# A state-space block after linear attention: subtractions behind the roots, row sums spread, and a product moved from VectorE to ScalarE

**Trace summary.** One profiled execution on the slowest core, in us unless ns is written; L12 is line 12 of the kernel. 1 busy time (PEld: TensorE's weight loads), 2 busy tenths in 40 slices (PEclk: granted clock), 3 DMA queues, 4 the chain that ended last, 5 costly groups with the idle time before them and its releaser, 6 DMA issues.

```text
span 376.2 us, 4175 instructions; the slowest of 8 cores (364.0 to 376.2 us)
## 1 busy us (share of the span) xinstructions
PE 314.5 (84%) x1486; PEld 232.0 (62%) x1486; DVE 322.0 (86%) x331; ACT 185.0 (49%) x348; POOL 233.9 (62%) x135
## 2 busy tenths in 40 slices
PE   6999998599989998877877858958949939929896
PEld 2888888444887535365565647647737727727652
DVE  6679964996669449998999999998999999999996
ACT  3623857242045252555775654585585445443420
POOL 3294447511000033688798998988989879879760
PEclk9988888768868866885985996996997987988999
DMA  7999998800000078770000000000000000000003
GB/s 210 321 338 208 339 341 250 283 0 0 3 0 2 10 230 262 217 293 1 0 2 0 0 1 2 0 0 2 0 0 3 0 0 2 0 1 2 0 0 113
DMA packets 6342, 32.31 MB, mean 86 GB/s; under 512 B 721, under 2 KB 849, under 8 KB 4274
## 3 DMA queue, kind: packets, MB, share of 16 engines
q1 hardware_dynamic: 6176, 31.92, 27.0%
q10 hardware_dynamic: 146, 0.13, 0.1%
HBM read 30.93 MB, written 1.11 MB: 85 GB/s over the span
## 4 chain that ended last, share of the span: by engine, by line
PE 48%; DVE 24%; issue 14%; DMA 5%; ACT 5%; POOL 2%; SPq 1%; DVEq 0%; POOLq 0%; ACTq 0%
DVE arena L972 13%; PE bankA L414 5%; PE bankA L520 5%; DVE arena L921 5%; PE bankB L370 5%; PE bankA L329 4%; PE bankB L535 4%; DMA arena<-bc_d 4%; PE bankB L455 3%; PE bankB L438 2%; PE bankB L329 2%; PE bankA L323 2%; PE bankB L507 2%; PE bankA L470 2%; PE bankB L359 1%
## 5 line engine op out<-in xcount | busy, mean ns | idle before, releaser
L1074 POOL TENSOR_TENSOR arena<-arena 128x1024 f32<-128x1024 f32 x63 | 151.2, 2401 | 36.6 <-DVE arena L972 36.6
L972 DVE TENSOR_TENSOR_SCAN arena<-bankA,arena 128x1024 f32<-128x1024 f32 x48 | 109.3, 2280 | 0.2
L715 ACT ACTIVATE bankA<-arena,neg_a 128x511 f32<-128x511 f32 x96 | 62.1, 680 | 69.2 <-DVE arena L972 66.8
L535 PEld LDWEIGHTS bankB<-ident,arena 128*128 128x128 f32 x496 | 61.7, 151 | 18.0 <-issue 9.4
L535 PE MATMUL bankB<-ident,arena 128*128 128x128 f32 x496 | 68.3, 288 | 4.9 <-ACT arena L726 4.6
L520 PE MATMUL bankA<-arena 128*128 128x128 f32 x256 | 46.2, 355 | 28.3 <-DVE arena L972 18.1
L520 PEld LDWEIGHTS bankA<-arena 128*128 128x128 f32 x256 | 43.3, 262 | 38.5 <-issue 22.3
L921 DVE TENSOR_TENSOR arena<-bankB,arena 128x1024 f32<-128x1024 f32 x47 | 56.8, 1208 | 1.5 <-DMA arena<-bc_d 0.6
L972 DVE TENSOR_TENSOR_SCAN arena<-decay,bankA 128x1024 f32<-128x1024 f32 x16 | 36.5, 2280 | 7.2 <-issue 7.2
L768 DVE SCALAR_TENSOR_TENSOR arena<-arena 128x1024 f32<-128x1024 f32 x20 | 29.9, 1529 | 2.5 <-issue 2.5
L455 PE MATMUL bankB<-arena,w_inz 128*128 128x512 f32 x64 | 31.7, 625 | 0.0
(11 more groups left out here) (159 smaller groups left out, 506.4 us busy)
## 6 DMA issues: line engine op xcount, KB each, us to landing
arena<-bc_d SPq DMA_DIRECT2D x14, 512.0 KB, 15.3
arena<-in_w_emb SPq DMA_DIRECT2D x4, 1024.0 KB, 20.7
arena<-in_w_ada SPq DMA_DIRECT2D x4, 1024.0 KB, 31.3
w_inx<-in_w_inx SPq DMA_DIRECT2D x1, 2048.0 KB, 16.3
arena<-in_w_gate SPq DMA_DIRECT2D x1, 2048.0 KB, 11.0
w_inz<-in_w_inz SPq DMA_DIRECT2D x1, 2048.0 KB, 16.4
arena<-in_w_out SPq DMA_DIRECT2D x1, 2048.0 KB, 9.4
arena<-in_x SPq DMA_DIRECT2D x4, 256.0 KB, 4.2
```

What stands on the lines that cost most here:

```text
L535: mm = pe.matmul(ybank[:, t * P:(t + 1) * P], work[u % WR][:, n, t * P:(t + 1) * P], ident[:, :], is_transpose=True, start=(k == 0 and n = ...
L715: e = act.activation(decay_of[:, n, 1:T], dt[:, c % DTS, 1:T], ACT.Exp, scale=neg_a[:, s:s + 1])
L972: dve.tensor_tensor_scan(flat(work[u % WR]), flat(decay_of), flat(put_in), 0.0, ALU.mult, ALU.add).then_inc(S["scanned"], 1)
L1074: pool.tensor_tensor(work[u % WR], work[u % WR], c_bc[:, NU * k:NU * (k + 1), :], ALU.mult).then_inc(S["hc_done"], 1)
```

**Old kernel.**

| what | value |
|---|---|
| median of 3 runs | 380.44 us (378.84 to 381.59) |
| the profiled execution's own time | 377.96 us |
| its span, slowest core (all: 364.0 to 376.2) | 376.2 us |
| busy: PE, DVE, ACT, POOL | 84%, 86%, 49%, 62% |
| chain that ended last: PE, DVE, issue, DMA, ACT, POOL | 48%, 24%, 14%, 5%, 5%, 2% |
| granted TensorE clock, cores 0 to 7 | 0.841, 0.837, 0.898, 0.920, 0.838, 0.847, 0.911, 0.906 |

**Task.**

```python
# first layer: attention linear in the length, 8 heads
xn = ln(x, ln_w, ln_b)
q = softmax((xn @ Wq + bq) by heads, axis=-1)
k = softmax((xn @ Wk + bk + mask) by heads, axis=time)
v = (xn @ Wv + bv) * mask
y = q @ (k^T v)
scale, shift = split(silu(c) @ W_emb + b_emb)
x = x + silu(ln(y, ln2_w, ln2_b) * (1 + scale) + shift) @ W_out + b_out
# second layer: selective scan, 1024 channels x 16 states
shift, scale, gate = split(silu(c) @ ada_w^T + ada_b)
xn = ln(x, ln_g, ln_b) * (1 + scale) + shift
x_in, z = split(xn @ in_proj^T)
u = silu(causal_conv4(x_in) + conv_b)
dt_r, B, C = split(u @ x_proj^T)
dt = softplus(dt_r @ dt_proj^T + dt_b);  A = -exp(A_log)
h[t] = h[t-1] * exp(dt[t] * A) + (dt[t] * u[t]) * B[t]      # per channel and state
y[t] = sum over states of h[t] * C[t] + u[t] * D
x = x + gate * ((y * silu(z)) @ out_proj^T)
```

**Patch.** On GpSimd the four subtractions of in_proj's weights go behind the four inverse roots of the attention's normalisation, and the diagonals of B go behind the first dt * u, the second of them behind the first product with C. On VectorE the row sums of w_ada are done at other places (two during the normalisation's end, two after the first residual add), and the four row sums of the gate, which were behind residual adds, follow the convolutions of tiles 3 to 6. The product `make_dtu`, which VectorE wrote to PSUM for each tile, is gone: ScalarE copies `dtu_sb`, GpSimd's (for tile 0 VectorE's) product in SBUF, to PSUM (`spread_dtu`), and ScalarE also copies the gate out of PSUM. On TensorE one `late_o` goes behind the last but one `reduce`.

```diff
@@ -246,10 +246,10 @@
 
         FIRST_Z_AT, FIRST_D_AT = (1, 3), 2
         P_BEHIND = [[], [], [], [], [], [0], [1, 2], [3, 4, 5, 6, 7]]
-        GATE_BEHIND = [[0, 1], [], [], [2, 3]]
+        GATE_BEHIND = [[], [], [], [0], [1], [2], [3], []]
         gate_in = [S["wgate_in"]] * 2
         EMB_BEFORE_K = 4
-        ADA_BEHIND_V, ADA_BEHIND_Y = [[], [0], [1], [2]], [3, 4, 5, 6, 7]
+        ADA_BEHIND_V, ADA_BEHIND_Y, ADA_BEHIND_X = [[], [0], [1], [2, 3]], [4, 5], [6, 7]
         block = ctx.enter_context(nc.Block())
 
         @block.sync
@@ -575,9 +575,9 @@
 
             reduce(LAST - 2)
             turn_last()
-            for t in (0, 1):
-                late_o(t, MIDDLE)
+            late_o(0, MIDDLE)
             reduce(LAST - 1)
+            late_o(1, MIDDLE)
             pe.wait_ge(S["bx_done"], dve_products(LAST))
             late_o(2, MIDDLE)
             late_o(3, MIDDLE)
@@ -655,6 +655,13 @@
                     conv_silu(j - 1)
             conv_silu(CT - 1)
 
+            def spread_dtu(c):
+
+                act.wait_ge(S["dtu_copied"], c + 1)
+                if c:
+                    act.wait_ge(S["bx_done"], c * ND)
+                act.activation(dtu, dtu_sb, ACT.Identity).then_inc(S["dtu_done"], 1)
+
             def evacuate(name, out):
                 act.wait_ge(*is_filled(name))
                 src = bank_of(name)[0:out.shape[0], :]
@@ -670,7 +677,6 @@
                     act.activation(sp[c % 2], bank_of(name), ACT.Abs, bias=column("dt_b", c)).then_inc(S["dt_abs"], 1)
                 elif part == 1:
                     if c >= DTS:
-                        act.wait_ge(S["dtu_done"], c - DTS + 1)
                         act.wait_ge(S["dtu_copied"], c - DTS + 1)
                         act.wait_ge(S["a_ready"], (c - DTS + 1) * UN)
                     act.activation(dt[:, c % DTS, :], bank_of(name), ACT.Relu, bias=column("dt_b", c)).then_inc(is_evacuated(name)[0], 1)
@@ -716,6 +722,12 @@
                     e.then_inc(S["a_ready"], 1)
                     if u == 0:
                         evacuate("T0", dtuT[:, 0, :])
+                        act.wait_ge(S["gate_mm"], 1)
+                        act.activation(gate_bc, gate_bank, ACT.Identity).then_inc(S["gate_sb"], 1)
+                        act.wait_ge(S["gate_sb"], 1)
+                        spread_dtu(0)
+                    if k == UN - 1 and c < CT - 1:
+                        spread_dtu(c + 1)
                     if u in FIRST_Z_AT:
                         j = FIRST_Z_AT.index(u)
                         evacuate(f"Z{j}", sz[:, j, :])
@@ -856,9 +868,6 @@
             for m in ADA_BEHIND_Y:
                 matvec(adav, w_ada, m, ada_in, S["ada_done"])
 
-            dve.wait_ge(S["ada_done"], 2 * DT)
-            columns(adav, adav[:, DT:], adav[:, 0:DT], scale1, shift1, "b_ada", "g1", "b1", 1)
-
             def xmT_parts(half):
                 for m in range(DT):
                     dve.wait_ge(S["xmT_done"], DT * half + m + 1)
@@ -876,12 +885,13 @@
                 if t % 2:
                     normalise(2, xh, x_sb, t - 1, S["xh_done"])
                     normalise(2, xh, x_sb, t, S["xh_done"])
-                for m in GATE_BEHIND[t]:
-                    matvec(gatev, w_gate, m, gate_in, S["gate_col"])
+                if t == 0:
+                    for m in ADA_BEHIND_X:
+                        matvec(adav, w_ada, m, ada_in, S["ada_done"])
+                    dve.wait_ge(S["ada_done"], 2 * DT)
+                    columns(adav, adav[:, DT:], adav[:, 0:DT], scale1, shift1, "b_ada", "g1", "b1", 1)
                 if t == 2:
                     xmT_parts(0)
-            dve.wait_ge(S["gate_col"], DT)
-            dve.tensor_tensor(gatev[:, :], gatev[:, :], cols[:, col["b_gate"]:col["b_gate"] + DT], ALU.add).then_inc(S["gate_done"], 1)
             xmT_parts(1)
 
             for j in range(CT):
@@ -891,17 +901,13 @@
                     dve.scalar_tensor_tensor(u[:, s:T], bankA[:, j % 4, 0:T - s], column("conv_w", 4 * j + 3 - s), u[:, s:T],
                                              ALU.mult, ALU.add).then_inc(S["conv_tap"], 1)
                     dve.wait_ge(S["conv_tap"], 3 * j + s)
+                for m in GATE_BEHIND[j]:
+                    matvec(gatev, w_gate, m, gate_in, S["gate_col"])
+            dve.wait_ge(S["gate_col"], DT)
+            dve.tensor_tensor(gatev[:, :], gatev[:, :], cols[:, col["b_gate"]:col["b_gate"] + DT], ALU.add).then_inc(S["gate_done"], 1)
             dve.wait_ge(*is_filled("P"))
             dve.tensor_copy(xd[0:XP, :], bank_of("P")[0:XP, :]).then_inc(is_evacuated("P")[0], 1)
 
-
-            def make_dtu(c):
-                dve.wait_ge(S["dt_done"], c + 1)
-                if c:
-                    dve.wait_ge(S["bx_done"], c * ND)
-                else:
-                    dve.wait_ge(S["gate_sb"], 1)
-                dve.tensor_tensor(dtu, dt[:, c % DTS, :], uy[:, c, :], ALU.mult).then_inc(S["dtu_done"], 1)
 
             def times_b(u):
 
@@ -953,8 +959,6 @@
                     if c and k in ADD_O_AT:
                         for name in [n for n in LONG[c] if n[0] in "AM"][ADD_O_AT.index(k):][:1]:
                             add_o(name)
-                    if k == UN - 1 and c < CT - 1:
-                        make_dtu(c + 1)
                     coming = next_on_dve(u)
                     if u and coming <= LAST and made < coming and coming // UN <= (u + 1) // UN:
                         times_b(coming)
@@ -970,10 +974,6 @@
                             dve.wait_ge(S["reduced"], u - WR + 1)
                         decay_of, put_in = turned_decay, slot[u % SLOTS]
                     dve.tensor_tensor_scan(flat(work[u % WR]), flat(decay_of), flat(put_in), 0.0, ALU.mult, ALU.add).then_inc(S["scanned"], 1)
-                    if u == 0:
-                        dve.wait_ge(S["gate_mm"], 1)
-                        dve.tensor_copy(gate_bc, gate_bank).then_inc(S["gate_sb"], 1)
-                        make_dtu(0)
 
             dve.wait_ge(S["scanned"], LAST + 1)
             dve.wait_ge(S["y_done"], CT - 1)
@@ -1031,20 +1031,28 @@
                 pool.wait_ge(S["q_rec"], t + 1)
                 q = q_sb[:, t, :].rearrange("p (h e) -> p h e", h=HEADS)
                 pool.tensor_tensor(q, q, rqsum[:, t, :].rearrange("p (h a) -> p h a", a=1).to_broadcast([P, HEADS, DH]), ALU.mult).then_inc(S["q_norm"], 1)
-            for k in range(DT):
+            def low_of_winx(k):
                 pool.wait_ge(S["winx_hi"], k + 1)
                 pool.tensor_tensor(winx_lo[:, k, :], w_inx[:, k, :], winx_hi[:, k, :], ALU.subtract).then_inc(S["winx_lo"], 1)
+
             for t in range(TT):
                 inverse_root(1, t)
+            for k in range(DT):
+                low_of_winx(k)
             for t in range(TT):
                 inverse_root(2, t)
 
             pool.wait_ge(S["bT_sb"], 1)
             pool.wait_ge(S["ada_done"], 2 * DT)
-            for p, k in enumerate(TURNED):
+
+            def diagonals(p):
+                k = TURNED[p]
                 eye = ident[:, :].rearrange("p (a b t) -> p a b t", a=1, b=1).to_broadcast([P, TT, NU, P])
                 rows_of_b = b_turned[:, :].rearrange("p (t n a) -> p t n a", t=TT, a=1)[:, :, NU * k:NU * (k + 1), :].to_broadcast([P, TT, NU, P])
                 pool.tensor_tensor(b_diag[p], eye, rows_of_b, ALU.mult).then_inc(S["diag_made"], 1)
+
+            pool.wait_ge(S["dtu_copied"], 1)
+            diagonals(0)
 
             def add_dt(c):
                 pool.wait_ge(*is_evacuated(f"D{c}"))
@@ -1054,6 +1062,7 @@
             def copy_dtu(c):
                 pool.wait_ge(S["dt_done"], c + 1)
                 pool.wait_ge(*is_filled(f"T{c - 1}"))
+                pool.wait_ge(S["dtu_done"], c)
                 if c == 1:
                     pool.wait_ge(S["bx_done"], 1)
                 pool.tensor_tensor(dtu_sb, dt[:, c % DTS, :], uy[:, c, :], ALU.mult).then_inc(S["dtu_copied"], 1)
@@ -1072,6 +1081,9 @@
                         pool.wait_ge(c_in[k * NU // GN], 16)
                     if u < LAST:
                         pool.tensor_tensor(work[u % WR], work[u % WR], c_bc[:, NU * k:NU * (k + 1), :], ALU.mult).then_inc(S["hc_done"], 1)
+                    if u == 0:
+                        for p in range(1, NP_):
+                            diagonals(p)
                     if k == FOLD_AT:
                         if c == 0:
                             pool.wait_ge(S["gate_sb"], 1)
```

**Effect.** New time over old: 0.9893, so faster.

The changed kernel takes 376.83 us (median of 8 runs, 376.21 to 389.34) against 381.02 us for the kernel before beside it (median of 8, 378.84 to 382.14). The ratio is 0.9893, with a 95% interval of 0.987 to 0.9917: about 4.1 us less. The profiled execution took 376.77 us, its slowest core (core 3) 374.9 us.

The account below looks back on a forecast made before the run. It took waits on GpSimd's subtractions, VectorE's product at four of seven scan hand-overs, and the last products to lie on the chain: 2.5 + 3 + 0.8 = 6.3 us saved, so 374.5 us, range 369.5 to 379.0.

Parts of the forecast that it names:

- The wait in front of the statistics goes, 3.5 us, and 1 us is taken back.: Attention's second normalisation: roots ahead of GpSimd's subtractions start the last statistics about 3.5 us earlier; 2.5 us counted.
- strongest way to a slower time: VectorE operations at 70 to 80 us each wait a whole subtraction, ScalarE's copy comes late at seven hand-overs: about 385 us.
- Taking the product off VectorE is worth 3 us at four hand-overs, as ScalarE's copy fits behind the last decays of a tile.: Scan hand-overs: VectorE loses a 0.72 us product and some 0.1 us gap, on the chain at four of seven: 3 us.
- Nothing is won ahead of the fourth scan, since transfers end last there.: Ahead of the fourth scan: savings worth nothing, as B and C rows arrive by a 14.27 us transfer depending on x_proj alone.
- The gate's row sums fill waits of the convolution: zero.: Convolution: the gate's row sums go into VectorE's waits, which together just hold them; counted as zero.
- The last reduction moved ahead of an output product, 0.8 us.: Kernel's end: a pair of output products moves behind the last reduction, taking about 0.8 us off the chain.
- The sum of 6.3 us: Whole kernel: 2.5 us from the normalisation, 3 from the scan hand-overs and 0.8 from the end, giving 374.5 us.

**Why the prediction was right in time and wrong in part of its sum.**

The main cause of the 4.1 us is the order of GpSimd's work in the attention. Before, its four subtractions of 2.3 us lay ahead of the roots and beside two tiny operations of VectorE that need 0.16 us each; these took 2.37 and 2.27 us, and the statistics of y started at 68.1 us. With the roots first they start at 65.4 us, and on cores whose TensorE is granted 0.81 of its clock 2.4 us of the 3.7 us that such a core gains are there by the fifth scan. With the subtractions behind the roots and the row sums moved, and nothing else, the slowest core near a clock of 0.84 went from 378.0 to 375.7 us; with the subtractions alone put back it took 378.4 us, against 374.8 for the whole change. These are four and five executions. The Trainium skill, "SBUF — State Buffer", section "Who interferes with whom", has it that a VectorE instruction with two SBUF inputs contends with a GpSimd instruction that reads SBUF, and that their shared ports are an exclusive lock. The trace agrees: the add of 512 columns with one input in PSUM took 0.68 us during a subtraction, the row sums with both in SBUF 3.23 to 3.36 instead of 1.2.

Point by point:

- *The wait in front of the statistics goes, 3.5 us, and 1 us is taken back.* Right in mechanism and near in size: 2.6 us earlier, 0.6 given back, 2.0 net, on cores granted less than the full clock. The bound was missing: the 0.6 us holds only while TensorE is the slower one. At full clock the four row sums beside the subtractions (11.6 us in place of 4.9) make TensorE wait 4.10 us, and the stage takes 40 us against 35.5 (before, it waited 0.83 us there): with this part alone the slowest such core took 373.3 us against 370.2, and over all executions beside it the kernel was slower than before, 377.74 us against 375.21. The forecast named row sums that wait for whole subtractions as its strongest way to a slower time, with 385 us (its own terms, 9.2 less 3.5 and seven times 0.7 us, give 391). The mechanism was real: 6.7 us of waiting where 9.2 were feared. The loss stayed at 3.1 us, since TensorE's products run meanwhile.
- *Taking the product off VectorE is worth 3 us at four hand-overs, as ScalarE's copy fits behind the last decays of a tile.* This step failed. Alone it gave a ratio of 1.001 (0.9957 to 1.0063). From the fifth scan on the scan became 0.9 us shorter. The copy came late at the hand-overs from tile 0 to 1 and from 1 to 2 (VectorE waited 2.56 and 1.31 us), and tiles 4 and 5, at whose starts the chain that ended last runs through ScalarE's silu and its table loads, took 28.3 and 28.7 us against 27.4 and 28.0. Tile 1 gained 0.1 us, tiles 2, 3 and 6 gained 0.9 to 1.3 us each. With the product put back on VectorE at these two and at those from tile 3 to 4 and from 4 to 5, the slowest core was 2.7 to 3.0 us faster than with the change. ScalarE's busy share of 49% said nothing of the places where it ends last.
- *Nothing is won ahead of the fourth scan, since transfers end last there.* Right: from x_proj's copy to the fifth scan 26.4 against 26.2 us, although the first scan starts 1.9 us sooner behind that copy; VectorE now waits for the transfers.
- *The gate's row sums fill waits of the convolution: zero.* Right at the lower clock (25.9 against 25.7 us), wrong at full clock, where VectorE has next to no waits and the stage grew from 22.2 to 23.4 us to 25.4 to 26.1.
- *The last reduction moved ahead of an output product, 0.8 us.* The mechanism was right, the size was not: 0.4 us. In the changed kernel the chain that ended last runs through eight products of TensorE without a wait until VectorE's last add, so that TensorE's own work came last.

The sum of 6.3 us was 2 us too high, 2.1 us from the second point and 0.4 us from the last, and 376.8 us lies inside the range of 369.5 to 379.0. (The sum taken from the median before, 380.44, gives 374.1 us and not 374.5.) What the forecast did not have is the condition on the whole result: over all executions the slowest core near a clock of 0.84 went from 378.0 to 374.8 us, and the slowest one at 0.88 or more from 370.2 to 373.2 us. On the second chip the change took 376.77 us, beside 380.49 us of the kernel before in executions most of which had cores at the lower clock, and against 371.2 to 375.2 us of those that had none. That the time came out faster, and inside the range, is to that extent luck: the forecast asked nothing of the clock, and on cores at full clock the change loses. That the first comparison was made where cores of the kernel before had the lower clock is read from its profile (0.84 on four cores) and its times (378.8 to 382.1 us), not from a clock of every run. Open stays whether the changed kernel draws more cores to the lower clock by itself: on the first chip all eight of its cores had it, where four had it before.

**What to carry to other kernels.**

Work that is spread over waits fits only at the clock at which those waits were seen: read the stage once on a core with TensorE at full clock, and ask which engine sets the pace then. Before a piece goes to a half idle engine, look at what stands ahead of it in that engine's list at each place where its result is wanted; a table load or a chain of another engine's products decides, not the busy share. And a subtraction of two SBUF tensors on GpSimd should not run beside short VectorE operations with two inputs in SBUF on the path, nor beside long ones that fill it.

**What the runs showed of the hardware.**

The same program had cores at full clock and cores at 0.81 in one execution, in pairs (0 and 1, 4 and 5 in the profile of the kernel before), and the share stayed at 0.81 through stretches with TensorE busy all of the time. Sixteen fp32 products of 512 columns took 8.57 us there and 7.03 us at full clock. The lower share is held evenly, with no longer stretches at 1.2 or at 2.4 GHz in it: one by one, the weight loads of these products start every 0.52 to 0.53 us (core 0 of the kernel before, 83 to 89 us), and every 0.42 to 0.43 us at full clock (core 3, 77 to 82 us). What picks the pair was not found.

A small store also landed only when a large load ahead of it in the queue had. Queue of SyncE in the kernel after, core 0 and then core 3: the load of `w_out`, the store of B and C (64 KB), the first load that waits for it.

```profile
123.93 0.33 SPq L286 DMA_DIRECT2D arena<-in_w_out  x1
129.91 0.33 SPq L291 DMA_DIRECT2D bc_d<-arena  x1
131.88 7.70 SPq L300 DMA_DIRECT2D arena<-bc_d  x14
```

```profile
125.96 0.33 SPq L286 DMA_DIRECT2D arena<-in_w_out  x1
131.93 0.33 SPq L291 DMA_DIRECT2D bc_d<-arena  x1
136.18 11.46 SPq L300 DMA_DIRECT2D arena<-bc_d  x14
```

The load of 2 MB took 7.7 and 10.0 us, so it ended at 131.6 and 136.0 us; the store landed within 0.3 us of that on both cores, 2.0 and 4.2 us after its issue. The same holds in all eight profiles on every core on which the load ended more than 1.5 us behind the store's issue: the store took 1.7 to 4.6 us and landed 0.1 to 0.3 us behind the load. Where the load had ended earlier, as on five of the six cores at 0.88 or more when the changed kernel ran on the second chip, it took 1.6 to 1.7 us. In the kernel before, too, the two slowest cores (0 and 5) had the late store, 3.6 and 4.0 us. Two of the three slowest cores of the changed kernel (3 and 6, with 374.9 and 374.8 us) had the late store, 4.2 and 4.6 us; the third (core 5, 374.5 us) had 2.5 us and began its statistics late. Moving that load was not tried.
